# Ten of eighteen up products of an expert layer issued one slot later, behind the next gate product

### What is the reference?

```python
qk = jnp.einsum('bhsd,bhtd->bhst', qr, kr) * mask
qk = qk / denom
out = jnp.einsum('bhst,bhtd->bhsd', qk, vr).transpose(0, 2, 1, 3)
...
scores = jnp.einsum('bshd,bthd->bhst', q, k) * scale
attn = jax.nn.softmax(scores, axis=-1)
ctx = jnp.einsum('bhst,bthd->bshd', attn, v).reshape(B, S, d)
X = X + ctx @ wo
h2 = rmsnorm(X, norm2_w).reshape(B * S, d)
...
shared = swiglu(h2, sh_gate, sh_up, sh_down)
gate = jnp.einsum('td,edf->etf', h2, e_gate)
up = jnp.einsum('td,edf->etf', h2, e_up)
eout = jnp.einsum('etf,efd->etd', jax.nn.silu(gate) * up, e_down)
spec = jnp.einsum('etd,te->td', eout, combine)
return X + (shared + spec).reshape(B, S, d)
```

### What was edited?

A list names ten slots whose unit issues its up product in the next slot, directly behind that slot's gate product, and into bank 5. It leaves out the last one or two sequences. VectorE multiplies by that up product in the next slot too, ahead of its work on that slot's gate. The other eight units stay as they were.

```diff
+LATE_UP = (0, 1, 2, 5, 9, 10, 12, 13, 14, 18)
...
+def late_up(s, b):
+
+    return s in LATE_UP and b < B - (1 if s >= CS else 2)
...
 def bank_uses(i):
...
+        u, of = unit_at(s - 1), (b if s - 1 >= CS else c)
+        if (Bs if s - 1 >= CS else C) and late_up(s - 1, of):
+            uses += [((f"up{u}", of), 5)]
         if s % NT == 0 and (Bs if s == 0 else A or (Bs and s == NT)):
             uses += [(f"T{(s // NT - 1) % 5}", 5)]
...
         if (Bs if s >= CS else C) and u >= 0:
-            uses += [((f"ga{u}", of), expert_bank("ga", u, of)), ((f"up{u}", of), expert_bank("up", u, of))]
+            uses += [((f"ga{u}", of), expert_bank("ga", u, of))]
+            if not late_up(s, of):
+                uses += [((f"up{u}", of), expert_bank("up", u, of))]
...
@@ TensorE
                     if has_unit:
                         gate(units, unit)
+                    past, of_past = unit_at(s - 1), (b if s - 1 >= CS else c)
+                    if (Bs if s - 1 >= CS else C) and late_up(s - 1, of_past):
+                        up(of_past, past)
...
-                    if has_unit:
+                    if has_unit and not late_up(s, units):
                         up(units, unit)
```

### What did one profiled run look like?

One profiled execution on the slowest core, in us unless ns is written; L12 is line 12 of the kernel. 1 busy time (PEld: TensorE's weight loads), 2 busy tenths in 40 slices (PEclk: granted clock), 3 DMA queues, 4 the chain that ended last, 5 costly groups with the idle time before them and its releaser, 6 DMA issues.

```text
span 2182.0 us, 37803 instructions
## 1 busy us (share of the span) xinstructions
PE 2103.9 (96%) x14308; PEld 1198.9 (55%) x14308; DVE 1600.5 (73%) x2866; ACT 1027.0 (47%) x1656; POOL 836.7 (38%) x840
## 2 busy tenths in 40 slices
PE   6889999999999999999999999999999999999987
PEld 3535465564656556465564646556465655646544
DVE  6557688786878868687786868778686886868634
ACT  3344445544454454444544444554445445443542
POOL 4122433434344333433433343333434433343424
PEclk8688999999999999999999999999999999999999
DMA  6020211303021030301203031130302103030101
GB/s 186 3 66 15 86 44 35 91 21 100 24 72 57 27 103 22 96 29 59 71 22 95 25 90 42 36 92 19 100 24 75 54 27 103 22 91 28 42 24 59
DMA packets 94933, 124.25 MB, mean 57 GB/s; under 512 B 13984, under 2 KB 43424, under 8 KB 94752
## 3 DMA queue, kind: packets, MB, share of 16 engines
q1 hardware_dynamic: 74592, 86.87, 13.2%
q10 hardware_dynamic: 20160, 34.95, 5.3%
HBM read 82.71 MB, written 39.06 MB: 56 GB/s over the span
## 4 chain that ended last, share of the span: by engine, by line
PE 86%; DVE 5%; POOL 3%; ACT 3%; issue 2%; DMA 0%; DVEq 0%; POOLq 0%; ACTq 0%
PE psum L514 80%; PE psum L520 4%; PE psum L665 2%; POOL gn L1482 2%; ACT arena L1259 2%; DVE mx L962 1%; DVE hid L1066 1%; DVE rsc L923 1%; POOL U L1489 0%; ACT Os L1263 0%; POOL U L1485 0%; DVE hid L1060 0%; POOL hid L1530 0%; DVE vr L897 0%; DVE gin L901 0%
## 5 line engine op out<-in xcount | busy, mean ns | idle before, releaser
L1259 ACT ACTIVATE arena<-psum 128x1024 f32<-128x1024 f32 x512 | 524.6, 1025 | 486.2 <-PE psum L514 484.9
L962 DVE TENSOR_REDUCE mx<-psum 128x2 f32<-128x1024 f32 x512 | 625.5, 1222 | 168.4 <-PE psum L514 163.4
L1530 POOL TENSOR_TENSOR hid<-hid,wbc 128x512 f32<-128x512 f32 x256 | 346.0, 1352 | 538.9 <-DVE hid L1066 513.9
L1060 DVE SCALAR_TENSOR_TENSOR hid<-hid,psum 128x512 f32<-128x512 f32 x288 | 197.2, 685 | 169.0 <-ACT hid L1333 168.6
L514 PE MATMUL psum<-hid,w_down 128*128 128x512 f32 x576 | 298.6, 600 | 3.6 <-POOL hid L1530 3.1
L1482 POOL TENSOR_TENSOR gn<-gn,neghalf 128x16 f32<-128x16 f32 x64 | 186.0, 2906 | 281.3 <-DVE gn L947 279.8
L514 PE MATMUL psum<-arena,vt 128*26 128x512 f32 x2048 | 279.4, 618 | 11.7 <-ACT arena L1259 11.7
L514 PE MATMUL psum<-qd,krm 32*128 32x128 f32 x2048 | 285.1, 279 | 2.1 <-ACT Us L1282 2.1
L514 PEld LDWEIGHTS psum<-qd,krm 32*128 32x128 f32 x2048 | 273.0, 193 | 20.9 <-ACT Us L1282 9.5
L514 PE MATMUL psum<-akp,aqp 24*128 24x512 f32 x1024 | 271.5, 512 | 3.3 <-DVE vt L1164 3.3
L514 PE MATMUL psum<-aqp,akp 26*128 26x512 f32 x1024 | 260.3, 503 | 12.7 <-ACT arena L1259 12.6
(11 more groups left out here) (178 smaller groups left out, 2955.4 us busy)
## 6 DMA issues: line engine op xcount, KB each, us to landing
wbc<-d_w ACTq DMA_DIRECT2D x128, 256.0 KB, 3.3
aqp<-d_aq SPq DMA_DIRECT2D x256, 48.0 KB
akp<-d_ak SPq DMA_DIRECT2D x256, 48.0 KB
d_aq<-aq_hi SPq DMA_DIRECT2D x32, 256.0 KB, 3.0
d_ak<-ak_hi SPq DMA_DIRECT2D x32, 256.0 KB, 4.0
x_in<-in_x SPq DMA_DIRECT2D x16, 256.0 KB, 3.7
d_aq<-aq_lo SPq DMA_DIRECT2D x16, 256.0 KB, 3.1
d_ak<-ak_lo SPq DMA_DIRECT2D x16, 256.0 KB, 4.0
```

The source lines that it names most:

```text
L962: v.tensor_reduce(mx[:, i, h:h + 2], pair(use, b), AX_X, ALU.max).then_inc(*read(use, b))
L1060: v.scalar_tensor_tensor(t, t, 1.0, bankof(f"ga{u}", b), ALU.add, ALU.mult).then_inc(*read(f"ga{u}", b))
L1259: a.activation(PT[:, k:k + 2, :], pair(use), ACT.Exp).then_inc(*read(use))
L1530: p.tensor_tensor(t, t, wbc[:, e % WB, :], ALU.mult).then_inc(hidw.sem, 1)
```

### How long did it take before?

| what | before |
|---|---|
| median of 3 runs, us | 2191.27 |
| profiled execution: time, span, us | 2183.85, 2182.0 |
| TensorE busy, us (share of span) | 2103.9 (96%) |
| VectorE busy, us (share) | 1600.5 (73%) |
| ScalarE busy, us (share) | 1027.0 (47%) |
| GpSimd busy, us (share) | 836.7 (38%) |
| mean granted TensorE clock | 0.974 |
| chain of waits: TensorE, VectorE | 86%, 5% |
| from 760 to 1032 us: idle of TensorE ahead of its matmuls that wait on another engine, us | 2.3 |

### What was predicted before the run?

TensorE was taken to bound the kernel where the change acts. Terms: 15 x (5 x 0.22 + 0.65) + 14 x (3 x 0.22 + 0.65) = about 45 us more, giving 2235 us, range 2205 to 2258 us.

### Did it help?

Change in run time: +2.5%.

The changed kernel took 2241.56 us (median of 4 runs, 2240.0 to 2250.57) against 2188.68 us before in the same session (4 runs): 1.025 times the time before, 95% interval 1.0211 to 1.0288, or 53 us more.

A forecast was written before the change was run, and what follows sets the result against it.

The forecast's parts named there:

- TensorE bounds the kernel, so each moment of issue is paid: Where the change acts, TensorE's matmuls follow without gaps (2.3 us waited in 272 us), so any growth in issue is paid.
- the first matmul shrinks, so the late product costs 0.70 us: In the next slot, three matmuls of about 0.24 us cost 0.70 us; the first shrinks from 0.33 us.
- the eight slots cost 0.22 us each: Slots 0, 1, 2, 9, 10, 12, 13, 14: each gives back about 0.5 us, costs 0.70 us in the next slot.
- slot 18 gives nothing back, 0.65 us is lost: Slot 18's values product already waits for the exponential behind the up product, so removal returns nothing; about 0.65 us lost.
- a wait of the next gate on bank 6 goes away and VectorE's mask comes later; these about cancel: The next gate's bank 6 wait disappears, VectorE's mask comes later in a few slots; net about zero.
- slot 5 loses the same, to the mask: Slot 5 has no values product; its retention sums wait for VectorE's mask, losing an estimated 0.65 us or so.
- The way to the other side: Exponential early, its wait short; about 146 moved products each save 0.1 plus some 0.05 us, near 2170 us; faster: chance 0.11.

### Why was the prediction right in direction and size, and where its steps were off?

The prediction said 2235 us (2205 to 2258), slower; measured were 2241.56 us, 53 us more than before where it had 45 us. The main cause is the one it named: in its old place the up product filled time in which TensorE would have stood for another engine, for ScalarE's exponential ahead of the values product and for VectorE's mask ahead of the retention sums. Taken out, it gave back less than the 0.70 us that it cost in the next slot: 0.60 us in slot 1, nothing in slots 18 and 5. Of the 3.72 us that a sequence took longer, the eight other moves made 0.94 us, that of slot 18 made 1.49 us and that of slot 5 made 1.26 us. In the last two, 1.04 us come from a bank that the moved product shares with a projection in slot 19, and 0.58 us from a lower TensorE clock behind slot 5; the prediction had neither.

That the two waits are the cause for the eight is shown by shortening them: with half of an exponential and half of a row maximum (VectorE's work ahead of the mask) left out of both kernels, the eight moves saved 16 us (2157.24 against 2173.46 us), while with the waits at full length they cost 17 us (2204.6 against 2187.89 us). With slot 5 alone moved, the kernel took 16 us more, and TensorE waited 18.0 us for the mask in all instead of 5.3 us. For slot 18 the cause is read from its rows: the values product started 1.61 us after the scores before and after the change, with 0.22 us of idle time in it before and 1.12 us after.

- Step "TensorE bounds the kernel, so each moment of issue is paid": held. One sequence took 3.72 us longer, and the span grew as the waits of TensorE did.
- Step "the first matmul shrinks, so the late product costs 0.70 us": held, 0.70 us.
- Step "the eight slots cost 0.22 us each": the mechanism was right, the size too large by nearly half. The prediction took the 1.71 us from scores to values product of slot 8, which has no up product; after the change it was 1.62 us in slot 1. Measured were 0.94 us for the eight together, 0.12 us each. (Its own readings, 0.70 us less 2.22 - 1.71 us, make 0.19 us and not 0.22 us.) It also named the exponential alone. The mask stands right behind: with half of the exponential left out and the mask as it was, the kernel with the eight moves gained 9 us, and the retention sums of slot 1 started only 0.04 us sooner after the scores; with half of the row maximum left out too, they started 0.30 us sooner.
- Step "slot 18 gives nothing back, 0.65 us is lost": nothing came back, as forecast, but the step "a wait of the next gate on bank 6 goes away and VectorE's mask comes later; these about cancel" failed. The wait on bank 6 did go away (0.18 us ahead of the gate of slot 19), but against it stood one that the prediction did not have: the late up product went into bank 5, which a projection right behind it in slot 19 also uses, and TensorE waited 0.78 us there for VectorE. Slots 18 to 0 cost 1.49 us. With that projection in bank 0 they took 14.14 us, 0.45 us more than before the change, so the shared bank makes 1.04 us.
- Step "slot 5 loses the same, to the mask": the wait was as forecast (0.68 us net in sequences without a fall of the clock), but the clock was left out of the sum. In 6 of 14 sequences the granted clock fell behind this wait, and slots 5 to 7 took 1.5 us more, so the stretch cost 1.26 us on average, 0.58 us of it by the clock.
- So the terms were mis-sized in both directions: 1.76 us forecast and 0.94 us measured for the eight, 1.3 us forecast and 2.75 us measured for the other two. That the total came out near is luck in so far as these errors offset each other.
- The way to the other side that the prediction called the strongest, an exponential early enough and some 0.15 us saved by each moved product, was real but closed: with both waits shortened the eight moves saved 1.20 us for each sequence (127.76 against 128.96 us), 0.15 us each.

### What carries over to other kernels?

Work that TensorE issues between a product and the reader of what another engine makes of it is a cover; before moving it, read from a slot that lacks it how long the wait is that comes out, and look for a second wait just behind the first: here shortening the first alone brought the later product forward by 0.04 us, shortening both by 0.30 us. A moved product also takes its bank along: list what else uses that bank in the slot it moves to. And when removing a wait brings nothing, compare the slots one by one, as the gain may be there and be lost elsewhere to the clock.

### What did the runs show of the hardware that was not expected?

A wait of 1.03 us in a stretch where TensorE was otherwise busy was followed by a fall of its granted clock in some sequences and not in others: the matmuls behind it went at 0.43 us from start to start instead of 0.23 us, and slots 5 to 7 of that sequence took 1.5 to 1.6 us longer. In one profiled execution of each kernel, the sequences with a fall were 6 of 14 with all ten late, 4 of 14 with slot 5 alone, 14 of 14 with all ten late and a projection of slot 19 in another bank, and 0 of 14 with the eight alone, while the wait itself was 1.02 to 1.03 us in each of the first three and 0.13 us in the last. A wait of 1.12 us in slot 18 was never followed by one. What decides it was not found. The Trainium skill, page "TensorE: Matmul & The Clock Gate", Part 1, says that the array's clock is either 1.2 or 2.4 GHz, by how busy TensorE has been; the trace agrees on two levels, with 0.43 us against 0.23 us for the same matmuls.

The same matmuls in another order show another busy time: with half of an exponential and half of a row maximum left out, TensorE was busy for 2106.2 us with the up products in place and for 2087.2 us with eight of them late. The Trainium skill, page "Perfetto Trace Analysis", section "Identifying the Most-Contended Engine", warns that the busy share of matmuls is no good measure of the distance to the roofline; the trace agrees in so far as the busy time of the same matmuls differed by these 19 us. The times of slots and stretches above are therefore read from the starts of matmuls, not from their durations.
